# Second-layer attention on Trainium2: probability rows turned by transposing DMAs instead of by TensorE

## The chip, the cores and the metric

The kernel runs as one program on all 8 cores of one Trainium2 chip. Every core computes its own 2 of the 16 graphs from the second stage on, and no data passes between cores. The metric is the device time of the slowest core, in microseconds (us).

## The reference, cut to what matters

Four graph layers follow one another, each on a layer-normed, rectified copy of x, and each adds its result to x. There are 16 graphs with N = 1024 nodes and D = 256 features. The change is in the third of them (called layer 2 here and in the code, layers being counted from 0), an attention in which the adjacency matrix multiplies the scores and a node mask removes keys:

```
h = jnp.maximum(_layernorm(x), 0.0)
intermediate = jnp.einsum('bsh,hd->bsd', h, W)
similarities = jnp.einsum('bsd,btd->bst', intermediate, h) * adj
masked = jnp.where(key_mask, similarities, -1e30)
attn = jax.nn.softmax(masked, axis=-1)
x = x + jnp.einsum('bst,bth->bsh', attn, h)
```

The last product contracts over t, the column of a row of `attn`. TensorE contracts over the partition axis, so each 128 x 1024 block of probability rows has to be turned into eight 128 x 128 blocks with t on the partitions.

## The kernel before

Layer 2 of a core handles its graphs q = 0 and q = 1 one after the other. Each graph is cut into T = 8 steps s of P = 128 rows. f32 values are carried through f16 products as a high and a low part: `pth` and `ptl` are the parts of the turned probabilities, `hh` and `hl` those of h. A product of two split operands is three f16 products.

All engines run instruction queues written out by hand. For layer 2 a step goes through them like this:

- TensorE (`e` in `layer2` of the tensor block) computes sim(s), 12 matmuls into one of four PSUM tiles (`bank`, 128 x 1024 f32). At s = 3 (`COVER_AT`) it does a piece of other work: the layer-1 product mlp(1,1) for q = 0, or the value product of the last step of q = 0 for q = 1. Then it turns step s - 2: 8 f32 transposes of `y` into another tile, the key `turn`. At s = 9 it also turns the parts of h that a later layer needs (`turns`). Last comes pv(s - 3), the value product, 24 matmuls with the turned parts.
- VectorE multiplies sim(s) by the adjacency row into `y[s % 2]`, adds the mask and finds the row maximum (one pass), negates it, and then makes the low part of turn(s - 2), `ptl` = tile - `pth`. After that it adds pv(s - 3), scaled by the reciprocal of the row sum, to x (`values`). At steps 3 to 7 it also works on the layer norm of a later layer (statistics, `shift`, `h_low`).
- ScalarE rounds the turned tile of step s - 2 to f16 (`pth`, line 1625), after pv(s - 4) has read the buffer, and then takes the exponential of step s in place (line 1668). After steps 5 and 6 it makes h of a later layer (line 1613) and its f16 copy (line 1620).
- GpSimd multiplies adjacency rows by the mask ahead of VectorE (line 1339). SyncE (SP) loads adjacency rows into a ring of three, as VectorE sets slots free.

The four PSUM tiles are handed out in the order of the list `order`. Tile `place` is reused by entry `place + 4`, after VectorE has read it (`bank_free`). `pth`, `ptl` and `y` have two buffers each, by step parity.

Of the kernel before, what the change touches and what calls it, by code (L numbers as in the profile page):

```python
# [6 lines left out]
ACT = mybir.ActivationFunctionType  # L7
# [1169 lines left out]
def layers_block(nc, S, x, adj, adj_t, mask, b1c, b2r, b3r, eps, keep, ahead, early, out):  # L1177
# [16 lines left out]
    for q in range(2):  # L1194
        order += [("int", q, d) for d in range(KD)]
        for s in range(T + 3):
            order += [("sim", q, s)] if s < T else []
            order += [COVER[q]] if s == COVER_AT else []
            order += [("turn", q, s - 2)] if 2 <= s <= T + 1 else []
            order += turned_in(*((2, 1), (3, 0))[q]) if s == T + 1 else []  # L1200
            order += [("pv", q, s - 3)] if s >= 3 and ("pv", q, s - 3) not in COVER else []
    for q in range(2):
# [5 lines left out]
    with ExitStack() as ctx:  # L1208
# [29 lines left out]
        h32 = {(1, 0): z, (1, 1): z, (2, 0): z, (2, 1): tmp, (3, 0): tmp, (3, 1): tmp}  # L1238
        normed = lambda layer, q: (zx if layer == 1 else xs)[q]
        pth, ptl = sb("d_pth", [P, 2, T, P], F16), sb("d_ptl", [P, 2, T, P], F16)  # L1240
        w1h, w1l = sb("d_w1h", [P, KD, H], F16), sb("d_w1l", [P, KD, H], F16)
        w2h, w2l = sb("d_w2h", [P, KH, D], F16), sb("d_w2l", [P, KH, D], F16)
        wlh, wll = sb("d_wlh", [P, KD, D], F16), sb("d_wll", [P, KD, D], F16)
# [27 lines left out]
            sem(f"d_first_{n}") for n in ("ends", "var", "rstd", "shift", "hh"))  # L1271
        hid32_done, hidh_done = sem("d_hid32_done"), sem("d_hidh_done")
        max_found = sem("d_max_found")
        max_done, prob_done, rinv_done = sem("d_max_done"), sem("d_prob_done"), sem("d_rinv_done")
        stored = sem("d_stored")
        block = ctx.enter_context(nc.Block())


        highs = [key for key in order if key[0] in ("agg", "hi2", "int", "turn", "hi3", "sup")]
        full = lambda key: place[key] + 1  # L1280
        free = lambda key: place[key] + 1 + BANKS
        hi = lambda key: highs.index(key) + 1
# [4 lines left out]
        @block.sync  # L1287
        def _(e):
            for dst, src in ((b1[:], b1c), (eps1[:], eps.partition_broadcast(P)), (bias[:, 0, :], b2r[0].partition_broadcast(P)),
                             (bias[:, 1, :], b3r[0].partition_broadcast(P))):  # L1290
                e.dma_start(dst, src).then_inc(consts_loaded, 16)

            def load_row(g):

                q, s = g // T, g % T
                e.dma_start(adjr[:, g % RING, :], adj[q, s * P:(s + 1) * P, :]).then_inc(row_loaded[g % RING], 16)

            for g in range(RING):
                load_row(g)
            for q in range(2):  # L1300
                after(e, neg_ready, q)
                e.dma_start(maski[:], mask[q].partition_broadcast(P)).then_inc(mask_loaded, 16)
            for g in range(RING, 2 * T):
                p = g - RING
                e.wait_ge(bank_free, free(("sim", p // T, p % T)))
                load_row(g)
            for q in range(2):
                result = out[q].rearrange("(t p) d -> p t d", p=P)
                for g, part in enumerate((slice(0, T // 2), slice(T // 2, T))):
                    e.wait_ge(bank_free, free(("out", q, g)))  # L1310
                    e.dma_start(result[:, part, :], xs[q][:, part, :]).then_inc(stored, 16)
            e.wait_ge(stored, 16 * 4)
# [48 lines left out]
        def _(e):  # L1361
# [82 lines left out]
            def values(q, r):  # L1444

                dst = into(("pv", q, r))
                e.wait_ge(bank_free, free(("turn", q, r)))
                products(dst[:, 0:D], [(a[:, r % 2, t, :], m[q][:, t, :]) for t in range(T)
                                       for a, m in ((pth, hh), (pth, hl), (ptl, hh))], True)

# [69 lines left out]
            def layer2(q):  # L1520
                e.wait_ge(bank_free, free(("lo2", q, 0)))
                e.wait_ge(w_lo, 3)
                for d in range(KD):
                    dst = into(("int", q, d))
                    for h, half in enumerate(halves):
                        products(dst[:, half], [(w[:, k, cut(d)], m[q][:, k, half]) for k in range(KD)
                                                for w, m in ((wlh, hth), (wlh, htl), (wll, hth))], h == len(halves) - 1)

                def sim(key, step, half):
                    return [(a[q][:, step, cut(key[2])], m[q][:, step, half])  # L1530
                            for a, m in ((zh, hth), (zh, htl), (zl, hth))]
                by_columns([("sim", q, s) for s in range(2)], sim,
                           [(bank_free, free(("int", q, 0))), (bank_free, free(("int", q, 1)))])
                for s in range(2, T + 3):
                    if s < T:
                        key = ("sim", q, s)
                        dst = into(key)
                        for h, half in enumerate(halves):
                            products(dst[:, half], sim(key, 0, half) + sim(key, 1, half), h == len(halves) - 1)
                    if s == COVER_AT and q == 0:  # L1540
                        by_rows([COVER[0]], mlp, [None, None])
                    elif s == COVER_AT:
                        values(0, T - 1)
                    if s <= T + 1:
                        r = s - 2
                        dst = into(("turn", q, r))
                        e.wait_ge(prob_done, sims(q, r) + 1)
                        for t in range(T):
                            mm = e.transpose(dst[:, cut(t)], y[:, r % 2, cut(t)], ident[:])  # L1549
                        mm.then_inc(bank_full, 1)  # L1550
                    if s == T + 1:
                        turns(*((1, 2), (0, 3))[q])
                    if s >= 3 and ("pv", q, s - 3) not in COVER:
                        values(q, s - 3)
# [27 lines left out]
        def _(e):  # L1582
# [72 lines left out]
            def layer2(q):  # L1655
                n, m = ((2, 1), (3, 0))[q]
                for d in range(KD):
                    high(("int", q, d), zh[q][:, d, :], tile(("int", q, d))[:])
                for s in range(T + 2):
                    if s >= 2:  # L1660
                        r = s - 2
                        if r >= 2:
                            e.wait_ge(bank_full, full(("pv", q, r - 2)))
                        key = ("turn", q, r)
                        high(key, pth[:, r % 2], tile(key)[:].rearrange("p (t n) -> p t n", t=T))
                    if s < T:
                        e.wait_ge(max_done, sims(q, s) + 1)
                        e.activation(y[:, s % 2, :], y[:, s % 2, :], ACT.Exp, bias=negmax[:, s % 2:s % 2 + 1],  # L1668
                                     accum_out=rowsum[:, s % 4:s % 4 + 1]).then_inc(prob_done, 1)
                    if s == 5:  # L1670
                        h_values(n, m)
                    if s == 6:
                        h_high(n, m)
                turned(*((1, 2), (0, 3))[q])
# [18 lines left out]
        def _(e):  # L1693
# [101 lines left out]
            def inverse(q, r):  # L1795

                e.wait_ge(prob_done, sims(q, r) + 1)
                e.reciprocal(rinv[:, r % 4:r % 4 + 1], rowsum[:, r % 4:r % 4 + 1]).then_inc(rinv_done, 1)

            def turned(q, layer):  # L1800

                key = (f"lo{layer}", q, 0)
                e.wait_ge(hi_done, hi((f"hi{layer}", q, 0)))
                e.wait_ge(bank_full, full(key))
                e.tensor_copy(htl[q], tile(key)[:].bitcast(F16).rearrange("p (k n) -> p k n", k=KD)).then_inc(bank_free, 2)
# [52 lines left out]
            def layer2(q):  # L1858
# [3 lines left out]
                for s in range(T + 3):  # L1862
                    if s < T:
# [1 line left out]
                        n = sims(q, s)  # L1865
                        e.wait_ge(bank_full, full(key))
                        e.wait_ge(row_kept, n + 1)
                        if s >= 2:
                            e.wait_ge(bank_full, full(("turn", q, s - 2)))
                        e.tensor_tensor(y[:, s % 2, :], tile(key)[:], adjr[:, (q * T + s) % RING, :], ALU.mult).then_inc(bank_free, 1)  # L1870
                        e.wait_ge(bank_free, free(key))

                        if s >= 2:
# [4 lines left out]
                        e.wait_ge(max_found, n + 1)  # L1878
                        e.tensor_scalar(negmax[:, s % 2:s % 2 + 1], rowmax[:, s % 2:s % 2 + 1], -1.0, None,  # L1879
                                        ALU.mult).then_inc(max_done, 1)  # L1880
                    if s == COVER_AT:
                        if q == 0:
                            add(COVER[0], 1, 1)
# [3 lines left out]
                    if 2 <= s <= T + 1:  # L1887
                        r = s - 2
                        if s >= T:
                            inverse(q, r)  # L1890
                        key = ("turn", q, r)
                        low(key, ptl[:, r % 2], tile(key)[:].rearrange("p (t n) -> p t n", t=T), pth[:, r % 2])
                    if s == T + 1:
                        turned(*((1, 2), (0, 3))[q])
                    if s >= 3 and ("pv", q, s - 3) not in COVER:
# [162 lines left out]
```

## Time and profile before

| | |
|---|---|
| time, median of 3 runs | 997.68 us (996.77 to 1003.62) |
| profiled execution, its own time | 998.35 us |
| span of the profiled core (core 3, the slowest) | 996.6 us |
| spans of the 8 cores | 987.9 to 996.6 us |
| TensorE busy | 885.3 us, 89% |
| VectorE busy | 811.1 us, 81% |
| ScalarE busy | 678.4 us, 68% |
| granted TensorE clock, mean of core 3 | 0.930 |

The span runs from the first to the last instruction of the core, and the profiled execution took 1.75 us more than that. Times in the rows below are microseconds from the start of the span. Matmuls are pipelined, so the 273 ns of one f32 transpose is its length from issue to end, and the next one is issued before that: the time of a group on the path is read from the chain of work, not from a sum of lengths. Layer 2 runs from about 824 us, where the product `int` of q = 0 begins, to about 944 us, where the last value product ends; the code of layer 3 follows.

### The profile page before, as it was taken

What the parts mean: (1) busy time and instruction counts of PE and PEld (TensorE: products, weight loads), DVE (VectorE), ACT (ScalarE), POOL (GpSimd) and SP (SyncE); (2) the same over time, 40 slices, a digit from 0 to 9 for tenths busy, and PEclk for the clock granted to TensorE, in tenths of its full rate; (3) what the DMA queues carried; (4) which work ended last, traced back from release to release, by engine and by line L of the source; (5) the groups of instructions that cost most, each with busy time, mean ns of one, the idle gap of its engine ahead of it and who ended that gap; (6) DMA issues with size and microseconds to landing.
All of it is one profiled execution on the core that took longest, in us unless ns stands there. A gap on an engine that the chain in (4) does not pass through costs nothing. (4 is left out here: it accounts for less than half of the span.)

```text
span 996.6 us, 15145 instructions; the slowest of 8 cores (987.9 to 996.6 us)
## 1 busy us (share of the span) xinstructions
PE 885.3 (89%) x5779; PEld 548.2 (55%) x5779; DVE 811.1 (81%) x1232; ACT 678.4 (68%) x807; POOL 255.1 (26%) x135
## 2 busy tenths in 40 slices
PE   2899994584499999999999999999949999999987
PEld 2799993463144444444444444444525656767876
DVE  4777755798879999999999999999768855869742
ACT  3899991693876888888889888888454252544530
POOL 1111110000324334243433333334211022414220
PEclk9999997555699999999999999999969999999989
DMA  8488833745266766787877777866230001212001
GB/s 225 138 255 260 286 128 105 220 167 153 85 185 207 213 225 212 246 282 221 268 257 234 240 240 232 262 207 220 82 107 11 22 1 64 85 38 90 2 22 65
DMA packets 59354, 163.48 MB, mean 164 GB/s; under 512 B 5272, under 2 KB 28432, under 8 KB 55184
## 3 DMA queue, kind: packets, MB, share of 16 engines
q1 hardware_dynamic: 56688, 158.31, 48.8%
q0 software_dynamic: 2592, 4.20, 2.6%
q8 instruction: 46, 0.75, 0.3%
q14 instruction: 28, 0.23, 0.1%
HBM read 147.61 MB, written 19.07 MB: 167 GB/s over the span
## 5 line engine op out<-in xcount | busy, mean ns | idle before, releaser
L893 PE MATMUL c_p_u<-c_masked,wh 128*128 128x512 f32 x896 | 395.9, 596 | 10.7 <-DVE c_masked L1045 10.5
L893 PEld LDWEIGHTS c_p_u<-c_masked,wh 128*128 128x128 f32 x896 | 168.2, 191 | 211.7 <-issue 197.0
L961 ACT ACTIVATE c_prob<-c_y,exp_bias,bend_sign 128x1024 f32<-128x1024 f32 x128 | 155.6, 1236 | 60.5 <-DVE c_y L1032 45.8
L1045 DVE TENSOR_TENSOR c_masked<-c_prob,adjr 128x1024 f32<-128x1024 f32 x128 | 177.5, 1418 | 4.1 <-PE c_p_u L893 2.9
L850 POOL TENSOR_TENSOR c_acc<-c_acc,c_prob 128x1024 f32<-128x1024 f32 x48 | 116.7, 2432 | 226.2 <-DVE c_acc L850 177.3
L1032 DVE SCALAR_TENSOR_TENSOR c_y<-c_p_e,line_scale,c_y 128x1024 f32<-128x1024 f32 x128 | 157.8, 1273 | 3.6 <-ACT c_y L943 3.6
L943 ACT ACTIVATE c_y<-eb,relu_bias,relu_scale 128x1024 f32<-128x1024 f32 x128 | 153.1, 1233 | 1.1
L282 PE MATMUL a_pw<-a_wt_hi,a_hth 128*128 128x256 f16 x256 | 70.9, 277 | 4.7 <-DVE a_htl L185 2.5
L229 ACT ACTIVATE a_h<-a_xin,a_shift,a_rstd 128x256 f32<-128x256 f32 x128 | 66.1, 600 | 12.9 <-DVE a_shift L179 12.9
L282 PE MATMUL a_pw<-a_wt_hi,a_htl 128*128 128x256 f16 x256 | 71.0, 277 | 0.0
L282 PE MATMUL a_pw<-a_wt_lo,a_hth 128*128 128x256 f16 x256 | 71.0, 277 | 0.0
L472 ACT ACTIVATE b_signs<-b_tb,ecol 128x1024 bf16<-128x1024 f32 x48 | 50.8, 1136 | 27.0 <-DMA b_tb<-tau_dram 26.7
L850 DVE TENSOR_TENSOR c_acc<-c_acc,c_prob 128x1024 f32<-128x1024 f32 x48 | 58.4, 1217 | 2.5 <-POOL c_acc L850 2.5
L623 DVE TENSOR_SCALAR b_above<-b_tb,ecol 128x1024 bf16<-128x1024 f32 x80 | 53.4, 745 | 8.4 <-DMA b_tb<-tau_dram 8.4
L850 POOL TENSOR_TENSOR c_acc<-c_prob 128x1024 f32<-128x1024 f32 x16 | 39.6, 2476 | 78.7 <-ACT c_prob L961 78.7
L171 POOL TENSOR_TENSOR a_rstd<-a_ve,minus_half 128x8 f32<-128x8 f32 x16 | 26.3, 1644 | 108.3 <-DVE a_ve L61 101.9
L1339 POOL TENSOR_TENSOR adjr<-adjr,d_kept 128x1024 f32<-128x1024 f32 x16 | 38.2, 2398 | 59.8 <-DMA adjr<-in_adj 59.8
L44 DVE BATCH_NORM_STATS2 a_st<-a_xin 128x6 f32<-128x256 f32 x128 | 43.2, 411 | 9.3 <-DMA a_xin<-in_x 9.2
L452 PE MATMUL b_pms<-b_mom,b_above 128*128 128x7 bf16 x640 | 30.1, 170 | 21.4 <-DVE b_above L623 21.3
L185 DVE TENSOR_TENSOR a_htl<-a_turned,a_hth 128x1024 f16<-128x1024 f32 x32 | 37.8, 1220 | 9.8 <-ACT a_hth L237 9.8
L893 PE MATMUL c_p_u<-c_pth,wh 128*128 128x512 f16 x128 | 37.2, 395 | 6.1 <-DVE c_ptl L1059 6.1
L1668 ACT ACTIVATE d_y<-d_y,d_negmax 128x1024 f32<-128x1024 f32 x16 | 18.4, 1148 | 32.7 <-DVE d_negmax L1879 32.7
(387 smaller groups left out, 1617.2 us busy)
## 6 DMA issues: line engine op xcount, KB each, us to landing
adjr<-in_adj_t SPq DMA_DIRECT2D x128, 512.0 KB, 5.8
a_xin<-in_x SPq DMA_DIRECT2D x16, 1024.0 KB, 8.9
wh_dram<-a_wh SPq DMA_DIRECT2D x16, 1024.0 KB, 10.6
wh<-wh_dram SPq DMA_DIRECT2D x16, 1024.0 KB, 7.1
b_tb<-tau_dram SPq DMA_DIRECT2D x16, 512.0 KB, 5.1
eb<-e_dram SPq DMA_DIRECT2D x16, 512.0 KB, 7.1
adjr<-in_adj SPq DMA_DIRECT2D x16, 512.0 KB, 3.9
c_rinv_all<-z_dram SPq DMA_DIRECT2D x15, 512.0 KB, 4.9
```

The lines of the kernel that those rows point to most:

```text
L44: e.bn_stats(st[:, t, :], x_rows(t)).then_inc(sems[0], 1)
L229: e.activation(h[:, t, :], xin[b % XS][:, t, :], ACT.Relu, bias=shift[:, b % 2, t:t + 1], scale=rstd[:, b % 2, t:t + 1]).then_inc(h_ready, 1)
L282: mm = e.matmul(dst[:, 0:part.shape[-1]], ht, part, start=(n == 0), stop=(n == len(parts) - 1), skip_group_check=True)
L472: e.activation(signs[:, n % RING, :], tb[b % TAUS][:], ACT.Sign, bias=ecol[:, t, b:b + 1], scale=-1.0).then_inc(signs_done, 1)
L623: e.tensor_scalar(above[:, m % RING, :], tb[b % TAUS][:], ecol[:, t, b:b + 1], None, ALU.is_lt).then_inc(above_done, 1)
L850: e.tensor_tensor(acc[:, b % 2, :], first, prob[:, g % PR, :], ALU.add).then_inc(acc_done, 1)
L893: mm = e.matmul(p_u[:, o, half(h)], w, p, start=(t == 0 and n < 2), stop=(t == T - 1 and n >= len(terms) - 2), skip_group_check=True)
L943: e.activation(y[:, g % YR, :], eb[b % 2][:], ACT.Relu, bias=rC[:, t, b:b + 1], scale=rA[:, t:t + 1]).then_inc(relu_done, 1)
L961: e.activation(prob[:, g % PR, :], y[:, g % YR, :], ACT.Exp, bias=shift[:, t, b:b + 1], scale=sg[:, t:t + 1]).then_inc(exp_done, 1)
L1032: e.scalar_tensor_tensor(y[:, g % YR, :], p_e[:], al[:, t, b:b + 1], y[:, g % YR, :], ALU.mult, ALU.add).then_inc(y_done, 1)
L1045: e.tensor_tensor(masked[:, g % MR, :], prob[:, g % PR, :], adjr[:, g % ADJ, :], ALU.mult).then_inc(mask_done, 1)
L1339: e.tensor_tensor(row, row, kept[q][:], ALU.mult).then_inc(row_kept, 1)
```

## The change

The probabilities are split before they are turned, and SP issues the turning as DMAs from SBUF to SBUF:

- TensorE loses the key `turn` and the 8 f32 transposes of each step. `order`, and with it the hand-out of PSUM tiles, has 16 entries fewer.
- ScalarE, right behind the exponential of step s, copies `y` to f16 into `yh`. It no longer rounds a PSUM tile.
- VectorE makes `yl` = `y` - `yh` of step s - 1 at step s, all operands in SBUF. Its wait for the turn of step s - 2, before it overwrites `y`, becomes a wait for its own `yl`.
- SP issues, for each of the 16 steps, two transposing DMAs of 128 x 1024 f16 (256 KB each), `yh` to `pth` and `yl` to `ptl`, after the value product that read the buffer before, and behind the load of the adjacency row three steps ahead. It waits in program order.
- The value product waits for both DMAs instead of for the low part on VectorE.
- `yh` lies in the memory of the mask row, `yl` in a slot of the adjacency ring that layers 1 to 3 don't use.

```
-            order += [("turn", q, s - 2)] if 2 <= s <= T + 1 else []
...
+        yh = maski[:].bitcast(F16).rearrange("p (c n) -> p c n", c=2)
+        yl = adjr[:, RING, :].bitcast(F16).rearrange("p (c n) -> p c n", c=2)
...
-            for g in range(RING, 2 * T):
-                p = g - RING
-                e.wait_ge(bank_free, free(("sim", p // T, p % T)))
-                load_row(g)
+            for n in range(2 * T):
+                q, s = n // T, n % T
+                if n + RING < 2 * T:
+                    e.wait_ge(bank_free, free(("sim", q, s)))
+                    load_row(n + RING)
+                if n >= 2:
+                    e.wait_ge(bank_full, full(("pv", (n - 2) // T, (n - 2) % T)))
+                for ready, turned, dst, src in ((yh_done, hi_turned, pth, yh), (yl_done, lo_turned, ptl, yl)):
+                    e.wait_ge(ready, n + 1)
+                    e.dma_start_transpose(dst[:, s % 2], src[:, s % 2, :]).then_inc(turned[s % 2], 16)
...
-                e.wait_ge(bank_free, free(("turn", q, r)))
+                e.wait_ge(hi_turned[r % 2], 16 * (sims(q, r) // 2 + 1))
+                e.wait_ge(lo_turned[r % 2], 16 * (sims(q, r) // 2 + 1))
...
-                    if s <= T + 1:
-                        r = s - 2
-                        dst = into(("turn", q, r))
-                        e.wait_ge(prob_done, sims(q, r) + 1)
-                        for t in range(T):
-                            mm = e.transpose(dst[:, cut(t)], y[:, r % 2, cut(t)], ident[:])
-                        mm.then_inc(bank_full, 1)
...
-                for s in range(T + 2):
-                    if s >= 2:
-                        r = s - 2
-                        if r >= 2:
-                            e.wait_ge(bank_full, full(("pv", q, r - 2)))
-                        key = ("turn", q, r)
-                        high(key, pth[:, r % 2], tile(key)[:].rearrange("p (t n) -> p t n", t=T))
...
+                for s in range(T):
+                    k = sims(q, s)
+                    e.wait_ge(max_done, k + 1)
+                    e.activation(y[:, s % 2, :], y[:, s % 2, :], ACT.Exp, bias=negmax[:, s % 2:s % 2 + 1],
+                                 accum_out=rowsum[:, s % 4:s % 4 + 1]).then_inc(prob_done, 1)
+                    e.wait_ge(prob_done, k + 1)
+                    after(e, hi_turned[s % 2], 16 * (k // 2))
+                    e.activation(yh[:, s % 2, :], y[:, s % 2, :], ACT.Copy).then_inc(yh_done, 1)
...
+            def probs_low(q, r):
+
+                k = sims(q, r)
+                e.wait_ge(yh_done, k + 1)
+                after(e, lo_turned[r % 2], 16 * (k // 2))
+                e.tensor_tensor(yl[:, r % 2, :], y[:, r % 2, :], yh[:, r % 2, :], ALU.subtract).then_inc(yl_done, 1)
...
-                        if s >= 2:
-                            e.wait_ge(bank_full, full(("turn", q, s - 2)))
+                        after(e, yl_done, n - 1)
...
+                    if 1 <= s <= T:
+                        probs_low(q, s - 1)
...
-                        key = ("turn", q, r)
-                        low(key, ptl[:, r % 2], tile(key)[:].rearrange("p (t n) -> p t n", t=T), pth[:, r % 2])
```

## Rows read from the trace of the kernel before

**Rows 1.** Busy time per engine in two stretches of layer 2 (windows view).

```profile
core 3: us, PE busy (x) PEld busy (x) DVE busy (x) ACT busy (x) POOL busy (x), PEclk, DMA share, GB/s
824.00:884.00 60.00, 59.23 (x437) 41.79 (x435) 45.53 (x76) 27.21 (x36) 21.94 (x9) 1.00 0.21 71
884.00:949.00 65.00, 63.52 (x480) 45.96 (x477) 50.48 (x92) 28.23 (x37) 18.36 (x8) 1.00 0.13 42
```

**Rows 2.** Waits in layer 2, 829 to 945: total us, times, longest.

```profile
DVE d_y L1870 <- PE d_bank L1549: 6.8, 4, 4.3
...
DVE d_ptl L1776 <- ACT d_pth L1625: 4.8, 4, 1.7
...
PEld d_bank L1370 <- DVE d_ptl L1776: 2.4, 3, 1.4
```

**Rows 3.** Groups by line, 829 to 945: busy us, mean ns, idle before.

```profile
L1876 DVE CUSTOM_DVE_ANT_0 d_y<-d_y,d_neg 128x1024 f32<-128x1024 f32 x16 | 22.0, 1376 | 0.1
...
L1776 DVE TENSOR_TENSOR d_ptl<-d_bank,d_pth 128x1024 f16<-128x1024 f32 x16 | 19.5, 1217 | 4.8 <-ACT d_pth L1625 4.8
...
L1549 PE MATMUL d_bank<-ident,d_y 128*128 128x128 f32 x128 | 16.6, 273 | 0.5 <-ACT d_y L1668 0.5
L1625 ACT ACTIVATE d_pth<-d_bank 128x1024 f16<-128x1024 f32 x16 | 16.2, 1014 | 17.3 <-PE d_bank L1549 17.3
...
L1771 DVE TENSOR_TENSOR d_hl<-own_u,d_hh 128x2048 f16<-128x2048 f32 x2 | 4.6, 2281 | 0.0
...
L1620 ACT ACTIVATE d_hh<-own_u 128x2048 f16<-128x2048 f32 x2 | 3.8, 1902 | 0.0
```

**Rows 4.** Groups by line, 700 to 1000: a low part made within SBUF.

```profile
L1788 DVE TENSOR_TENSOR d_hidl<-own_u,d_hidh 128x1024 f16<-128x1024 f32 x8 | 9.8, 1226 | 0.3
```

**Rows 5.** Chain that ended last, in order of time: start, us, what.

```profile
838.54 2.59 PE d_bank L1370 x12
...
881.18 7.83 PE d_bank L1370 x48
889.01 3.90 PE d_bank L1377 x18
...
933.28 2.78 PE d_bank L1370 x24
936.06 0.87 PE d_bank L1549 x8
...
938.72 10.49 PE d_bank L1370 x96
```

**Rows 6.** VectorE in order of time: start, length, and idle before it.

```profile
847.38 1.22 DVE L1870 TENSOR_TENSOR d_y<-d_bank,adjr 128x1024 f32<-128x1024 f32 x1 [4.29 <-PE d_bank L1549]
...
870.20 1.23 DVE L1776 TENSOR_TENSOR d_ptl<-d_bank,d_pth 128x1024 f16<-128x1024 f32 x1 [1.67 <-ACT d_pth L1625]
...
904.31 1.23 DVE L1870 TENSOR_TENSOR d_y<-d_bank,adjr 128x1024 f32<-128x1024 f32 x1 [1.55 <-PE d_bank L1549]
...
931.85 0.15 DVE L1879 TENSOR_SCALAR d_negmax<-d_rowmax 128x1 f32<-128x1 f32 x1
...
933.05 0.48 DVE L1855 SCALAR_TENSOR_TENSOR d_x<-d_bank,d_rinv,d_x 128x256 f32<-128x256 f32 x1
```

**Rows 7.** ScalarE, first step of q = 0, in order of time.

```profile
836.10 1.15 ACT L1668 ACTIVATE d_y<-d_y,d_negmax 128x1024 f32<-128x1024 f32 x1 [5.58 <-DVE d_negmax L1879]
837.15 0.18 ACT L1668 ACTIVATION_READ_ACCUMULATOR d_y<-d_y,d_negmax 128x1 f32 x1
```

**Rows 8.** DMA queue of the whole span, and adjacency row loads (median us to landing).

```profile
q1 hardware_dynamic: 56688, 158.31, 48.8%
...
adjr<-in_adj SPq DMA_DIRECT2D x16, 512.0 KB, 3.9
```

**Rows 9.** Such loads by their line: SP's instruction (ns min/median/max), and landing.

```profile
L1296 SPq DMA_DIRECT2D adjr<-in_adj x16: 327/328/1120, 737.2 to 912.2; - x16
...
DMA to landing us min/median/max: 3.7/3.9/9.6
```

**Rows 10.** DMA rate in 40 slices of 895 to 902, two row loads.

```profile
GB/s 0 0 47 117 70 187 398 328 421 398 398 375 117 94 23 23 117 187 187 351 281 351 374 351 375 351 24 23 47 23 47 70 0 164 281 304 257 374 445 398
```

More of the change, by code:

```diff
@@ L1273, in layers_block @@
         max_found = sem("d_max_found")
+        yh_done, yl_done = sem("d_yh_done"), sem("d_yl_done")
+        hi_turned, lo_turned = ([sem(f"d_{n}_turned{k}") for k in range(2)] for n in ("hi", "lo"))
         max_done, prob_done, rinv_done = sem("d_max_done"), sem("d_prob_done"), sem("d_rinv_done")
@@ L1276, in layers_block @@
         block = ctx.enter_context(nc.Block())
-        highs = [key for key in order if key[0] in ("agg", "hi2", "int", "turn", "hi3", "sup")]
+        highs = [key for key in order if key[0] in ("agg", "hi2", "int", "hi3", "sup")]
         full = lambda key: place[key] + 1
@@ L1658, in layer2 @@
                     high(("int", q, d), zh[q][:, d, :], tile(("int", q, d))[:])
-                for s in range(T + 2):
-                    if s >= 2:
-                        r = s - 2
-                        if r >= 2:
-                            e.wait_ge(bank_full, full(("pv", q, r - 2)))
-                        key = ("turn", q, r)
-                        high(key, pth[:, r % 2], tile(key)[:].rearrange("p (t n) -> p t n", t=T))
[L1666 to L1669, printed above, removed]
+                for s in range(T):
[6 more added lines that the diff above has]
+                    e.activation(yh[:, s % 2, :], y[:, s % 2, :], ACT.Copy).then_inc(yh_done, 1)
                     if s == 5:
```

## The prediction, made before the run

> **What bounds the kernel now.** I read the windows of layer 2 first, then the waits, then the chain, and last VectorE in order of time. The windows show TensorE busy for 59.23 of 60 us and 63.52 of 65 at a granted clock of 1.00, VectorE for three quarters, ScalarE for less than half, the DMA engines for a fifth or less [rows 1]. That looks like a stage with one limit, TensorE. The waits correct it: VectorE waited 6.8 us for the f32 transposes and 4.8 us for ScalarE's rounding of the turned tile, and TensorE's weight loads in turn waited 2.4 us for the low part that VectorE makes [rows 2]. The chain changes over between the two engines for the same reason. So layer 2 has two limits that hold each other through the turn: a transpose comes late, VectorE comes late with the next row, TensorE gets its low part late. The reader should see that VectorE has little room: what it lost to those two waits, 11.6 us, bounds what VectorE's own queue can win back before it is the only limit.
>
> **The change, part by part.** *Transposes leave TensorE.* Eight take 0.87 us on the chain [rows 5], so 16 steps free 16 x 0.87 = 13.9 us of TensorE. This is the most that the change can give if nothing else limits. (The group's mean of 273 ns [rows 3] is pipelined length and isn't used.)
>
> *VectorE's work stays.* The low part of a turned tile took 1217 ns from PSUM [rows 3]; the nearest row for the same operation with both operands in SBUF and the same shapes is 1226 ns [rows 4]. So 16 x 0.01, nothing. It only moves: step s now makes the low part of s - 1 instead of s - 2. The wait that is added, for `yh`, stands ahead of the value sums of that step and the next multiplication. In the first step ScalarE's exponential starts at 836.10 and its sum is read by 837.33 [rows 7]; a copy of 1.0 us follows, so `yh` is there at 838.4, while VectorE, which goes on to the next row at once, needs another multiplication, maximum and negation, 1.2 + 1.4 + 0.2 us [rows 3, 6], until 838.6 or later: hidden, with little to spare there and more in later steps, which are longer.
>
> *ScalarE's work stays.* 1014 ns of rounding from PSUM [rows 3] becomes a copy within SBUF; half of a copy of 2048 columns is 1902 / 2 = 951 ns [rows 3]. Its wait for a turned tile goes, and with it VectorE's 1.67 us behind the long h work of step 5 [rows 6].
>
> *Added on SP:* 32 transposing DMAs of 256 KB, and every row load now stands behind the two transposes of the step before. A row load has about three steps, over 15 us, until VectorE needs it, against 3.9 us to land [rows 8] and GpSimd's pass, so the rows stay hidden as long as SP itself keeps up.
>
> *What a transpose costs is shown by no row of this trace.* From below: row loads of 512 KB run at 350 to 420 GB/s in the slices [rows 10], about 1.4 us of flow, and land after 3.9 us [rows 8], so some 2.5 us is start and completion. By the same rate 256 KB would flow in 0.7 us and land after 3.2 us; a crossing of SBUF could save a little on that, not more than the 0.3 us of SP's instruction [rows 9] would hide. From above: the queue's packets took 0.488 x 16 x 996.6 us / 56688 = 137 ns each on an engine [rows 8]. A transpose works on blocks of 128 columns, so a row of a block is 256 B; if each of the 128 x 8 such pieces cost a packet, an engine has 64 of them: 8.8 us. I take the lower end, since source rows are 2 KB contiguous and the packets of this queue are of a similar size (158.31 MB / 56688 = 2.8 KB [rows 8]), and keep 8.8 us for the range.
>
> Two pages of the Trainium skill disagree about the price. "DMA: Bandwidth & Descriptors", Latency and other measured facts, gives 261 GB/s for a DMA transpose with a non-contiguous middle dimension, by which one would flow in an estimated 1.0 us and the forecast would stand. "VectorE: DVE Perf Modes", The three transpose paths, gives 1309 ns for a 128 x 128 block by the DMA crossbar, and advises TensorE where PSUM is an acceptable destination: eight blocks one after another would be an estimated 10.5 us. No run so far shows either.
>
> *The sum.* A transposition has time from the end of pv(s - 2) to the start of pv(s): one value product (24 of the 96 matmuls of 10.49 us, 2.6) and two sims of 2.59 us [rows 5], 7.8 us for the high part, and some 6 us for the low one, which VectorE makes only after the maximum of the next row. With 3.2 us both are hidden, and VectorE sets the pace. Its gains, from its idle times: in q = 0, 4.29 + 0.48 us before multiplications and 1.67 + 0.73 us before low parts [rows 2, 6] = 7.2 us (0.48 is half of what the 6.8 us leave after 4.29 and 1.55; 0.73 half of what the 4.8 us leave after 1.67 in each graph). Of these some 0.8 us comes back at the end of q = 0, because the low half of `turns` waits for `h_low`, a wait that the last transposes covered: 6.4 us. In q = 1, 1.55 + 0.48 + 1.67 = 3.7 us go before the last maximum, but by then VectorE has made one low part more (1.2 us): 2.5 us. In q = 1 the cover at step 3 is only one value product, so pv(1,0) waits some 0.8 us for its landing: -0.8. At the end, before: 931.85 (last negated maximum [rows 6]) to the end of layer 3's first product at 938.72 + 10.49 = 949.2 [rows 5] is 17.35 us. After: VectorE makes a low part, a value sum, `h_low` and the last low part, 1.2 + 0.5 + 2.3 + 1.2 [rows 3, 6] with gaps 5.4 us; landing 3.2; pv 2.8; two product tiles 48 x 0.109 = 5.2 [rows 5]: 16.6 us, so +0.75. Together 6.4 + 2.5 - 0.8 + 0.75 = 8.9 us, less than TensorE's 13.9. Layer 3 follows as before. The profiled execution would take 998.35 - 8.9 = 989.5 us (its span 996.6 with 1.75 us around it). It lies 0.67 us above the median of the runs, so I forecast 997.68 - 8.9 = 988.8 us.
>
> **The rivals.** *1. SP's queue becomes the pace.* Two transposes and a row load per step share one queue and 16 engines. If a transpose occupies them for T us, a step can't be shorter than 2T + 0.33. The first can start at 838.5; sixteen steps; where q changes, the queue runs dry from the landing of the second last step of q = 0 until the first `yh` of q = 1 (value product and `int` 7.8, two sims 3.9 [rows 5], VectorE's three passes 2.8, exponential 1.2, copy 1.0: 16.7, less the one step that it has to do); then 2 us of landing, 2.7 + 5.2 us of products. 838.5 + 16 (2T + 0.33) + 16.7 - 2T - 0.33 + 2 + 7.9 - 949.2 = 30 T - 79 us against before. It decides from T = 2.6 us on: 3.0 gives +11, 3.3 gives +20 or 1018 us, 4.0 gives +41 or 1039 us. For it: all pieces are new to the trace, and 2.6 us is near the low end of 0.7 to 8.8. Against it: the DMA engines are four fifths idle here [rows 1]. Chance 0.23 for T of 2.6 to 4.1 us.
>
> *2. The pieces of 256 B each cost a packet.* T = 8.8 us gives +185, 1183 us; chance 0.17 for all above 4.1 us. The estimate of 10.5 us from "VectorE: DVE Perf Modes" would give 1234 us.
>
> *3. Throughput suffices, but landing takes 5 to 6 us* (a row load took 9.6 us at the most, 3.9 in the median [rows 9]). Then pv waits in most steps, since the low part has only 6 us, and the last value product waits longest: the 8.9 us shrink to between 5 and nothing. 995 us, chance 0.12.
>
> **How the numbers follow.** The forecast, T under 2.6 us with a landing under 4.5 us, has 0.48; it reaches from 984 us (TensorE's full 13.9) to 992. A measurement of this kernel tells about 1% from no change, so the marks are 987.7 and 1007.7 us. Faster by more: 0.17 of the 0.48. Within: the other 0.31, all 0.12 of rival 3, and 0.05 of rival 1 (T under 2.95): 0.48. Slower: 0.18 + 0.17 = 0.35. The range leaves out rival 2 and the last of the forecast's low end: 984.5 to 1040. The forecast's own range is 984.5 to 992.
>
> **What would show it right or wrong.** Right: no f32 transposes by TensorE in 824 to 940, VectorE without idle time from the first row to `h_low`, transposes landing in 3 to 4 us, the value products waiting for a DMA only around pv(1,0) and pv(1,7), layer 2 shorter by about 9 us. Rival 1 or 2: value products and ScalarE's copies wait for transposes in every step, SP's issues follow one another without a wait for `yl`, the step is 2T. Rival 3: the same waits, with SP waiting for `yl` or pv. Wrong altogether would be a VectorE pass within SBUF that takes much more than 1226 ns beside the DMAs, or a lower granted clock in the stage.

## The result: 0.3% slower, and the profile after

The changed kernel took 1002.42 us in the median of 22 runs against 998.64 us for 22 runs of the kernel before; the ratio is 1.0031, 95% interval 1.0017 to 1.0045. Runs in which one die's cores ran at a lower clock are left out of every ratio in this document, but not out of the medians. The forecast was 988.8 us with a range of 984.5 to 1040: the time lies in the range, but the forecast was a gain of 8.9 us and there is a loss of 3.1 (0.31% of 998.64).

The profiled execution took 1001.93 us, its slowest core again core 3 with a span of 1000.1 us. The windows view of layer 2 answers to [rows 1]:

```profile
core 3: us, PE busy (x) PEld busy (x) DVE busy (x) ACT busy (x) POOL busy (x), PEclk, DMA share, GB/s
824.00:884.00 60.00, 53.79 (x363) 35.17 (x362) 52.35 (x74) 27.94 (x36) 21.30 (x9) 0.94 0.65 136
884.00:949.00 65.00, 54.93 (x380) 36.00 (x378) 54.45 (x77) 27.93 (x36) 19.79 (x8) 0.97 0.53 110
```

TensorE lost its transposes, but it now waits as well: it is idle for 16 us of the two stretches, where it was idle for 2 before, and its granted clock fell from 1.00 to 0.94 and 0.97. VectorE, whose work the prediction left as it was, is busy for 52.35 instead of 45.53 us in the first and 54.45 instead of 50.48 in the second. From a graph's first multiplication to its last low part VectorE waits for no other engine by the waits view (the line is shown below), so VectorE sets the pace there, and what lengthens its passes lengthens the layer. The groups by line, 829 to 955 (busy us, mean ns, idle before), say where, and answer to [rows 3, 4]:

```profile
L1805 DVE TENSOR_TENSOR adjr<-d_y,d_maski 128x1024 f16<-128x1024 f32 x16 | 32.0, 1998 | 0.0
...
L1882 DVE CUSTOM_DVE_ANT_0 d_y<-d_y,d_neg 128x1024 f32<-128x1024 f32 x16 | 23.0, 1440 | 0.1
...
L1669 ACT ACTIVATE d_maski<-d_y 128x1024 f16<-128x1024 f32 x16 | 16.9, 1057 | 0.9 <-DMA d_pth<-d_maski 0.4
```

The first row is the low part, made within SBUF (`yl` shows as adjr, `yh` as d_maski, by the memory that they lie in). Its 16 passes take 32.0 us; those of before took 19.5 from PSUM. A mean of 1998 ns hides two kinds, which the view of the line (ns min/median/max) gives away:

```profile
L1805 DVE TENSOR_TENSOR adjr<-d_y,d_maski x16: 1216/1226/3149, 839.0 to 942.6; 128x1024 f16<-128x1024 f32 x16
```

The median is the 1226 ns of [rows 4]; seven of the 16 take 2.95 to 3.15 us. The next rows are VectorE in order of time: three of the long passes, a short one, a shift and a slow maximum:

```profile
839.05 2.97 DVE L1805 TENSOR_TENSOR adjr<-d_y,d_maski 128x1024 f16<-128x1024 f32 x1
...
844.81 1.22 DVE L1805 TENSOR_TENSOR adjr<-d_y,d_maski 128x1024 f16<-128x1024 f32 x1
...
848.82 2.95 DVE L1805 TENSOR_TENSOR adjr<-d_y,d_maski 128x1024 f16<-128x1024 f32 x1
...
863.82 2.95 DVE L1805 TENSOR_TENSOR adjr<-d_y,d_maski 128x1024 f16<-128x1024 f32 x1
...
867.09 1.69 DVE L1766 SCALAR_TENSOR_TENSOR d_shift<-d_sums,d_rstd 128x8 f32<-128x8 f32 x1
...
934.42 4.32 DVE L1882 CUSTOM_DVE_ANT_0 d_y<-d_y,d_neg 128x1024 f32<-128x1024 f32 x1
```

And GpSimd, in order of time, of the same kernel:

```profile
838.80 2.13 POOL L1348 TENSOR_TENSOR adjr<-adjr,d_kept 128x1024 f32<-128x1024 f32 x1 [34.98 <-DMA adjr<-in_adj]
848.53 2.15 POOL L1348 TENSOR_TENSOR adjr<-adjr,d_kept 128x1024 f32<-128x1024 f32 x1 [7.60 <-DMA adjr<-in_adj]
...
862.89 5.86 POOL L1348 TENSOR_TENSOR adjr<-adjr,d_kept 128x1024 f32<-128x1024 f32 x2
...
933.13 4.53 POOL L1339 TENSOR_TENSOR wh<-wh,d_bias 128x2048 f32<-128x2048 f32 x1 [4.18 <-ACT own_u L1616]
```

Lay one over the other. Each long pass of VectorE begins while a pass of GpSimd runs, and ends 1.1 us after that pass's end: GpSimd's first ends at 838.80 + 2.13 = 840.93 and VectorE's low part at 842.02; 850.68 and 851.77; 937.66 and 938.74 for the maximum. A shift of 8 columns, which took 0.16 us in the first experiment below, takes 1.69 us and ends with GpSimd's 868.75. The short low part at 844.81 has no GpSimd pass beside it. So the long passes look like waiting, not like slow work.

The waiting goes both ways. Here a row pass of GpSimd (second row) began half a microsecond into VectorE's `h_low` (first row) and took 3.76 us instead of 2.13:

```profile
877.64 2.28 DVE L1771 TENSOR_TENSOR d_hl<-own_u,d_hh 128x2048 f16<-128x2048 f32 x1
```

```profile
878.14 3.76 POOL L1348 TENSOR_TENSOR adjr<-adjr,d_kept 128x1024 f32<-128x1024 f32 x1 [3.24 <-DMA adjr<-in_adj]
```

In the kernel before, GpSimd and low parts overlapped too, without effect: there GpSimd, then VectorE,

```profile
862.35 7.97 POOL L1339 TENSOR_TENSOR adjr<-adjr,d_kept 128x1024 f32<-128x1024 f32 x3
```

```profile
863.27 1.22 DVE L1776 TENSOR_TENSOR d_ptl<-d_bank,d_pth 128x1024 f16<-128x1024 f32 x1
```

with one operand in PSUM. These overlaps gave theory G: a VectorE pass whose operands all lie in SBUF can't run beside a GpSimd pass, and the change put 16 such passes where passes from PSUM had been. (The last experiment narrows the condition.) The rival, D, is that the transposing DMAs, which read and write SBUF, slow them; they run in the same steps. That `yl` lies in the ring whose rows GpSimd writes can't be the condition: the maximum and the shift touch neither the ring nor the mask row, and they wait too. The waits view of the changed kernel, 829 to 955, shows the other new thing, TensorE waiting for low parts to be turned, and of VectorE's multiplications only the wait before each graph's first row (total us, times, longest):

```profile
PE d_bank L1379 <- DMA d_ptl<-adjr: 14.5, 8, 3.0
...
DVE d_y L1876 <- PE d_bank L1386: 3.2, 2, 1.6
```

The transposes themselves were cheap. The DMA view of the same stretch has queue, packets, MB and share, then KB where known and the median us to landing:

```profile
q1 hardware_dynamic: 35664, 15.21, 57.8%
...
adjr<-in_adj SPq DMA_DIRECT2D x13, 512.0 KB, 4.6
d_pth<-d_maski SPq DMA_TRANSPOSE x16, 4.2
d_ptl<-adjr SPq DMA_TRANSPOSE x16, 2.8
```

### The profile page after: what moved, and what is told of

Read it like the earlier page. It is cut to its first block and busy times, and to the rows that moved or that the text cites. A ratio compares the mean times of both kernels' runs of the same rounds, so it can differ in the third digit from the quotient of the medians.

```text
span 1000.1 us, 14933 instructions; the slowest of 8 cores (993.1 to 1000.1 us)
## 1 busy us (share of the span) xinstructions
PE 875.8 (88%) x5651; PEld 535.8 (54%) x5651; DVE 822.7 (82%) x1232; ACT 679.6 (68%) x807; POOL 260.1 (26%) x135
## 5 line engine op out<-in xcount | busy, mean ns | idle before, releaser
L893 PE MATMUL c_p_u<-c_masked,wh 128*128 128x512 f32 x896 | 396.0, 596 | 10.7 <-DVE c_masked L1045 10.5
L1045 DVE TENSOR_TENSOR c_masked<-c_prob,adjr 128x1024 f32<-128x1024 f32 x128 | 173.8, 1387 | 7.0 <-PE c_p_u L893 4.7
L229 ACT ACTIVATE a_h<-a_xin,a_shift,a_rstd 128x256 f32<-128x256 f32 x128 | 66.1, 600 | 12.4 <-DVE a_shift L179 12.4
L1379 PE MATMUL d_bank<-d_hh,d_pth 128*128 128x256 f16 x128 | 36.8, 288 | 14.5 <-DMA d_ptl<-adjr 14.5
```

What stands on the lines that cost most here:

```text
L229: e.activation(h[:, t, :], xin[b % XS][:, t, :], ACT.Relu, bias=shift[:, b % 2, t:t + 1], scale=rstd[:, b % 2, t:t + 1]).then_inc(h_ready, 1)
L893: mm = e.matmul(p_u[:, o, half(h)], w, p, start=(t == 0 and n < 2), stop=(t == T - 1 and n >= len(terms) - 2), skip_group_check=True)
L1045: e.tensor_tensor(masked[:, g % MR, :], prob[:, g % PR, :], adjr[:, g % ADJ, :], ALU.mult).then_inc(mask_done, 1)
L1379: mm = e.matmul(dst, a, m, start=(n == 0), stop=(n == len(parts) - 1))
```

## The experiments

### GpSimd's row passes left out of the changed kernel

Left out is the multiplication of the adjacency rows by the kept mask; VectorE's addition of -1e30 to the masked columns, right behind it, excludes them without it, so the outputs are the same.

```
-            mask_rows(0, 0, 6)
             rstds(ln(2, 1))
-            mask_rows(0, 6, T)
-            mask_rows(1, 0, 6)
             rstds(ln(3, 0))
-            mask_rows(1, 6, T)
...
-                        e.wait_ge(row_kept, n + 1)
+                        e.wait_ge(row_loaded[n % RING], 16 * (n // RING + 1))
```

> The changed kernel, in which GpSimd no longer multiplies the adjacency rows of layer 2 by the kept mask (16 passes left out; the addition of -1e30 by VectorE, which excludes the masked columns, stays). Theory G: in the changed kernel 7 of VectorE's 16 low parts took about 2.95 us instead of 1.22 because a pass of GpSimd was running beside a VectorE pass with both operands in SBUF. Then all low parts take 1.22 to 1.23 us (group 19.6 us instead of 32.0), the shifts about 0.4 instead of 1.69, and the time falls by 9 to 14 us against the changed kernel, to 988 to 993 us, ratio to before 0.989 to 0.995. Rival D: the transposing DMAs, which read and write SBUF, slow the low parts. Then they stay near a mean of 2.0 us and the time stays within 3 us of the changed kernel, ratio to before 1.000 to 1.006.

Measured: ratio to before 0.9903 (0.9874 to 0.9931), median 989.72 us. All 16 low parts are short, and a shift takes 0.16 us (0.4 was expected); groups by line:

```profile
L1878 DVE CUSTOM_DVE_ANT_0 d_y<-d_y,d_neg 128x1024 f32<-128x1024 f32 x16 | 23.0, 1438 | 0.1
L1801 DVE TENSOR_TENSOR adjr<-d_y,d_maski 128x1024 f16<-128x1024 f32 x16 | 19.6, 1224 | 0.0
```

The 32 transposes still run, so D fails here. The low parts fell by 32.0 - 19.6 = 12.4 us and the ratio by 1.0031 - 0.9903 = 0.0128, or 12.8 us, give or take 3 by the two intervals. The granted clock of the first stretch came back to 1.00 as well (0.97 in the second), so a share of the 12.8 us may be the clock's; it isn't separated. The maxima together stayed at 23.0 us through one pass, which stands beside GpSimd's 4.5 us bias addition:

```profile
918.63 4.84 DVE L1878 CUSTOM_DVE_ANT_0 d_y<-d_y,d_neg 128x1024 f32<-128x1024 f32 x1
```

### The same passes left out of the kernel before

The edit is the same, with the same part left out.

> Control: the kernel before with the same 16 GpSimd passes left out. Theory G: there only the pass for the row maximum has both operands in SBUF (mean 1376 ns for a least of 1204), so the gain is small: that group falls by 2 to 3 us, the time by 0 to 4 us, ratio 0.996 to 1.000. If leaving the passes out simply helps any version as much (a rival to G as the cause of the difference), the ratio is 0.986 to 0.991.

Measured: ratio 1.0007 (0.9980 to 1.0035). The maximum fell from 22.0 [rows 3] to its least, and the low parts from PSUM stayed:

```profile
L1772 DVE TENSOR_TENSOR d_ptl<-d_bank,d_pth 128x1024 f16<-128x1024 f32 x16 | 19.5, 1218 | 4.0 <-ACT d_pth L1621 3.9
L1872 DVE CUSTOM_DVE_ANT_0 d_y<-d_y,d_neg 128x1024 f32<-128x1024 f32 x16 | 19.4, 1211 | 0.1
```

So the passes of GpSimd cost the kernel before nothing that can be measured, and the changed kernel about 12.8 us. What was gained in this kernel's maxima shows up as waiting for TensorE's transposes: VectorE's wait for them is 9.9 us here, 6.8 in [rows 2].

### Transposes that nobody reads, in the kernel before

```
+            e.wait_ge(mask_loaded, 32)
+            for n in range(2 * T):
+                e.wait_ge(bank_free, free(("sim", n // T, n % T)))
+                if n + RING < 2 * T:
+                    load_row(n + RING)
+                for half in range(2):
+                    after(e, spare_turned[half], 16 * n)
+                    e.dma_start_transpose(ddst[:, half], dsrc[:, half, :]).then_inc(spare_turned[half], 16)
```

> The kernel before with 32 transposing DMAs of 128 x 1024 f16 added on SP, two behind each row load, from the mask row's memory into the spare ring slot; nothing reads their result, so it is their traffic alone. Theory G: no VectorE or ScalarE group of layer 2 changes by more than 1 us and the ratio is 0.998 to 1.003. Rival D: VectorE's passes over SBUF (the maximum, mean 1376 ns) grow by a quarter or more, and the time grows by 5 to 15 us, ratio 1.005 to 1.015.

Measured: ratio 1.0009 (0.9990 to 1.0028). The engines' groups don't move, while the DMAs run (groups by line, then the DMA view):

```profile
L1885 DVE CUSTOM_DVE_ANT_0 d_y<-d_y,d_neg 128x1024 f32<-128x1024 f32 x16 | 22.4, 1401 | 0.1
...
L1785 DVE TENSOR_TENSOR d_ptl<-d_bank,d_pth 128x1024 f16<-128x1024 f32 x16 | 19.5, 1218 | 4.3 <-ACT d_pth L1634 4.2
L1677 ACT ACTIVATE d_y<-d_y,d_negmax 128x1024 f32<-128x1024 f32 x16 | 18.4, 1148 | 32.6 <-DVE d_negmax L1888 32.6
```

```profile
q1 hardware_dynamic: 35664, 15.21, 67.0%
...
adjr<-d_maski SPq DMA_TRANSPOSE x32, 4.7
```

D is refuted by this run, in which as many transposes in the same layer moved no group of VectorE or ScalarE by more than 0.4 us, and by the first, in which the long low parts went and the transposes stayed.

### GpSimd's passes placed beside VectorE's passes from PSUM

```
                     e.wait_ge(row_loaded[g % RING], 16 * (g // RING + 1))
+                    after(e, yl_done, g - RING + 1)
...
             def add_bias3(q):
+                e.wait_ge(yl_done, 2 * T)
...
-            mask_rows(0, 0, 6)
+            mask_rows(0, 0, 7)
             rstds(ln(2, 1))
-            mask_rows(0, 6, T)
+            mask_rows(0, 7, T)
```

The same was done for q = 1. Nothing is left out.

> The changed kernel with GpSimd's 13 later row passes each held until VectorE has finished a low part (the row three steps back), so that they run beside the value sum and the multiplication, which read PSUM; row 6 is masked ahead of the layer norm's power, and the first bias addition waits for the last low part. No arithmetic is left out. Theory G: at most 3 of the low parts and maxima stay above 1.5 us, each by less than before, and the time falls by 7 to 13 us against the changed kernel, ratio to before 0.990 to 0.997. Rival D: nothing but the order of GpSimd changes, the low parts stay at a mean near 2.0 us, ratio 1.001 to 1.008.

Measured: ratio 0.9970 (0.9953 to 0.9986), about 6.1 us less than the changed kernel; expected were 7 to 13. Groups by line:

```profile
L1884 DVE CUSTOM_DVE_ANT_0 d_y<-d_y,d_neg 128x1024 f32<-128x1024 f32 x16 | 24.0, 1501 | 0.1
L1807 DVE TENSOR_TENSOR adjr<-d_y,d_maski 128x1024 f16<-128x1024 f32 x16 | 21.5, 1344 | 0.0
...
L1768 DVE SCALAR_TENSOR_TENSOR d_shift<-d_sums,d_rstd 128x8 f32<-128x8 f32 x3 | 4.2, 1396 | 0.6 <-POOL d_rstd L1335 0.6
```

Fifteen low parts are short, one takes 3.15 us. My count of "at most 3" long passes was wrong: a GpSimd pass of 2.13 us is longer than the gap of one value sum and one multiplication, and five maxima and both shifts are hit instead (1.7 to 2.8 us each). It is still a version with the whole arithmetic that is faster than both kernels, by 0.3% and 0.6%.

### No row passes, and the bias addition held back

The first experiment with `e.wait_ge(yl_done, 2 * T)` in `add_bias3`; the same multiplication is left out.

> The changed kernel without GpSimd's row passes (as in the run a_no_gpsimd_rows, where only the row maximum of the last step still took 4.84 us, beside GpSimd's 4.5 us bias addition), and with that bias addition held until VectorE has made the last low part. Theory G: the maximum takes 1.22 us there, its group 19.4 us, and the time falls by 2 to 4 us more, ratio to before 0.984 to 0.990, the forecast's 8.9 us or more. Rival (that maximum was slowed by a transposing DMA that happened to run): it stays near 4.8 us and the ratio stays at 0.990.

Measured: ratio 0.9873 (0.9838 to 0.9908), median 988.12 us. In layer 2 no low part and no maximum waits any more:

```profile
L1802 DVE TENSOR_TENSOR adjr<-d_y,d_maski 128x1024 f16<-128x1024 f32 x16 | 19.6, 1224 | 0.0
...
L1879 DVE CUSTOM_DVE_ANT_0 d_y<-d_y,d_neg 128x1024 f32<-128x1024 f32 x16 | 19.4, 1211 | 0.1
```

The long maximum is gone, as G has it, and it is the best version here, 1.3% under the kernel before. The intervals of 0.9903 and 0.9873 overlap, so that the step between them pays in time as well isn't shown.

### The row passes done twice, in both kernels

```
-                    e.tensor_tensor(row, row, kept[q][:], ALU.mult).then_inc(row_kept, 1)
+                    e.tensor_tensor(row, row, kept[q][:], ALU.mult).then_inc(row_once, 1)
+                    e.wait_ge(row_once, g + 1)
+                    e.tensor_tensor(row, row, kept[q][:], ALU.mult).then_inc(row_kept, 1)
```

> The changed kernel with each of GpSimd's 16 row passes done twice (the mask is 0 or 1, so the second pass changes nothing): the suspected cost doubled. Theory G: more low parts and maxima fall beside a GpSimd pass, the two groups grow by 5 to 20 us together over the changed kernel's 55.0, and the time by 3 to 15 us, ratio to before 1.006 to 1.018. Rival D (DMAs): no change against the changed kernel, 1.000 to 1.006.

> Control: the kernel before with the row passes done twice. Theory G: the low parts read PSUM and stay at 1.22 us; only maxima are hit, their group grows by 2 to 8 us over 22.0, and the time by 0 to 6 us, ratio 1.000 to 1.006, less than in the changed kernel.

Measured: 1.0175 (1.0137 to 1.0214) in the changed kernel, 1.0110 (1.0073 to 1.0147) in the kernel before. The groups by line of the changed kernel, and of the kernel before:

```profile
L1807 DVE TENSOR_TENSOR adjr<-d_y,d_maski 128x1024 f16<-128x1024 f32 x16 | 37.2, 2327 | 0.0
...
L1884 DVE CUSTOM_DVE_ANT_0 d_y<-d_y,d_neg 128x1024 f32<-128x1024 f32 x16 | 28.5, 1783 | 0.1
```

```profile
L1878 DVE CUSTOM_DVE_ANT_0 d_y<-d_y,d_neg 128x1024 f32<-128x1024 f32 x16 | 29.3, 1831 | 0.1
L1872 DVE TENSOR_TENSOR d_y<-d_bank,adjr 128x1024 f32<-128x1024 f32 x16 | 19.6, 1222 | 13.9 <-PE d_bank L1551 5.4 <-POOL adjr L1341 4.5 <-PE d_bank L1379 3.2
L1778 DVE TENSOR_TENSOR d_ptl<-d_bank,d_pth 128x1024 f16<-128x1024 f32 x16 | 19.5, 1216 | 2.0 <-ACT d_pth L1627 1.9
```

The low parts behave as G says: they grow in the changed kernel (32.0 to 37.2) and stay in the kernel before (19.5). But the time of the control grew by 1.1% where at most 0.6% was expected: its maxima were hit for 7.3 us, and multiplications waited 4.5 us for rows that GpSimd had not finished. That second effect I had not counted, so this pair bears on G by its groups, not by its times.

### The low part replaced by a copy

```
-                e.tensor_tensor(yl[:, r % 2, :], y[:, r % 2, :], yh[:, r % 2, :], ALU.subtract).then_inc(yl_done, 1)
+                e.tensor_copy(yl[:, r % 2, :], y[:, r % 2, :]).then_inc(yl_done, 1)
```

> The changed kernel in which the low part is replaced by a plain copy of y to f16 (the subtraction of the high part is left out): one operand in SBUF instead of two, the same bytes out. If only passes with two operands in SBUF wait for GpSimd, every copy takes about 0.7 us, as the copy of the same shape in layer 1 does, also beside GpSimd. If any pass from SBUF to SBUF waits, 5 or more of the 16 copies take over 1.5 us.

Measured: 997.46 us, a single run, so its time isn't used. Six of the 16 copies take 2.4 to 2.6 us instead of 0.69, again those that begin beside a GpSimd pass (VectorE in order of time):

```profile
863.17 2.43 DVE L1805 CAST adjr<-d_y 128x1024 f16<-128x1024 f32 x1
...
870.19 0.69 DVE L1805 CAST adjr<-d_y 128x1024 f16<-128x1024 f32 x1
```

A long copy ends about 0.55 us after GpSimd's pass, where a low part ends 1.09 after it. So two operands aren't needed for the wait. The condition isn't "any pass that reads SBUF" either: in the changed kernel the layer-norm statistics (four in 1.40 us from 853.34) ran at their usual length beside GpSimd's pass of 853.56.

## Why the prediction was wrong, point by point

**The step that failed: "VectorE's work stays. ... So 16 x 0.01, nothing."** It priced the pass within SBUF at 1226 ns from a row of layer 1 in which no GpSimd pass ran beside it, and looked for a difference in length only. The term measured 32.0 - 19.5 = 12.5 us; leaving GpSimd's passes out took 12.4 of them away, and with them about 12.8 us of time in the changed kernel and none in the kernel before. The rows for it were in the trace before: the maximum, whose operands are in SBUF, had a mean of 1376 ns [rows 3] for a least of 1204, and its long ones ended 1.1 us after a GpSimd pass (GpSimd, then VectorE: 900.35 and 901.43):

```profile
898.22 2.13 POOL L1339 TENSOR_TENSOR adjr<-adjr,d_kept 128x1024 f32<-128x1024 f32 x1 [18.03 <-DMA adjr<-in_adj]
```

```profile
899.57 1.86 DVE L1876 CUSTOM_DVE_ANT_0 d_y<-d_y,d_neg 128x1024 f32<-128x1024 f32 x1
```

The text named "a VectorE pass within SBUF that takes much more than 1226 ns beside the DMAs" as what would make it wrong: the pass was right, the cause wasn't the DMAs, and it had been given no chance of its own. The other sign named there, a lower granted clock in the stage, came too: 0.94 and 0.97 for 1.00. Measured against full speed that is at most 0.06 x 60 + 0.03 x 65 = 5.6 us of TensorE's work, an estimate; in the version without row passes and with the bias addition held back the clock was 1.00 in both stretches.

The Trainium skill has the mechanism. "SBUF — State Buffer", Who interferes with whom, says that VectorE and GpSimd share a pair of SBUF ports, that a VectorE instruction with two SBUF inputs contends with a GpSimd instruction that reads SBUF, that one in a two-port mode (which a copy can enter) contends with GpSimd too, and that whichever issues second is blocked until the other is done, while a DMA doesn't contend with an engine. The runs here agree: blocked to the end (842.02 after 840.93), in either order (GpSimd's 3.76 us), copies blocked too, statistics not, DMAs without effect (ratio 1.0009). That the ports are the cause is the page's word; the runs show the waiting and when it occurs. The prediction named GpSimd's pass only as part of what a row needs and gave this contention no term.

**Transposes leave TensorE, 13.9 us; VectorE wins back 8.9.** The sum agrees with the runs once the failed term is removed; its parts weren't measured one by one. Without GpSimd's rows the changed kernel is 9.7 us under before (1 - 0.9903 of 998.64; 6.9 to 12.6 by the interval), where the sum said 8.9. With the bias addition held back as well it is 12.7 (9.2 to 16.2), but then the maxima are also shorter than they were before, by 22.0 - 19.4 = 2.6 us, which the sum didn't contain.

**What a transpose costs.** The value was about right and its reason wrong. Landing took 2.8 us for low parts and 4.2 for high parts, which are issued while a row load is under way; 3.2 was assumed. But the 256 B pieces do each become a packet. The queue of the kernel before in the same stretch, 829 to 955:

```profile
q1 hardware_dynamic: 1872, 6.82, 16.3%
```

So the changed kernel has 35664 - 1872 = 33792 packets more, and 33792 / 32 / 16 = 66 per engine and transpose. They are just quick: (0.578 - 0.163) x 16 x 126 us / 33792 = 24.8 ns each, against 137 ns for the mean packet of the run before, so that a transpose occupies an engine for about 1.6 us: an estimate, which takes the row loads' packets to be as long as before. That is under the 2.6 at which rival 1 begins, and far from the 8.8 of rival 2. For the two pages of the Trainium skill that disagreed: the estimate of 10.5 us, from 1309 ns per block in "VectorE: DVE Perf Modes", is refuted by the 2.8 us; 1.6 us is nearer to the estimate of 1.0 us from "DMA: Bandwidth & Descriptors".

**ScalarE's copy, the order of SP, the rows.** Near enough: 1057 ns per copy for 951 assumed; SP kept up, for it waited for `yl` 15 times, 34.7 us in all, and no multiplication waited for a row in the changed kernel.

**Waits for landing only around pv(1,0) and pv(1,7).** Wrong, as a consequence: TensorE waited in 8 places, 14.5 us, because the low parts came late. Without GpSimd's rows 2.6 us were left.

**Rivals 1 to 3** didn't happen. The case that did had no entry, and that the time fell within 1% of before, which had 0.48, and inside the range was luck: it came by another mechanism than any that the 0.48 was made of.

## What to carry to other kernels

When a change moves the source of a VectorE pass from PSUM to SBUF, look at what GpSimd runs in that stretch: a pass that costs nothing beside VectorE passes from PSUM can add all that remains of it to a pass within SBUF that begins while it runs. Look for it as two lengths of one instruction in a group, and lay the long ones over GpSimd's instructions. Here dropping a redundant GpSimd pass turned a loss of 0.3% into a gain of 1.0%, and holding it to gaps that were a little too short for it gave a gain of 0.3%; a shorter pass, or a gap long enough, wasn't tried.

## What the runs showed of the hardware

- A VectorE pass with two operands in SBUF, or an f32 to f16 copy within SBUF, that begins while GpSimd works on rows in SBUF ends about its own length (less 0.13 us) after GpSimd's pass, whatever remained of that: a low part 1.09 us after (2.95 us beside 2.15), a maximum 1.08 (4.32 beside 4.53), a copy 0.55. A GpSimd pass that begins second waits likewise (3.76 us for 2.13). VectorE passes with one operand in PSUM kept their 1.22 us, and the statistics theirs.
- A transposing DMA of 128 x 1024 f16 within SBUF held SP's queue for 1.22 us (a plain 512 KB load 0.33 [rows 9]) and landed after 2.8 us in the median of the low parts, 4.2 for the high parts, which ran beside a row load. Thirty-two of them moved no group of VectorE or ScalarE by more than 0.4 us.
- The granted clock of TensorE was 1.00 (its upper level, 2.4 GHz) in layer 2 before, and 0.94 and 0.97 in the two stretches after. There it went to the lower level, 1.2 GHz, for a part of the time (mean 0.56 in 874 to 879, 0.70 in 934 to 939), just behind stretches in which TensorE had waited for low parts (busy for 2.78 us of 869 to 874 and of 929 to 934). What this costs wasn't tried by itself.
